# Axial attention over 64 rows: layer-norm rows written by ScalarE, eps on GpSimd, filling products and another order in the last pairs

## The diff under test

- From step 4 on, the normalised rows are written by ScalarE: four activations (`xn = xg * rstd + shift`), one for each image row, put between the second gate and the first q copy of a step. GpSimd computes the factor and the offset in columns of four; its two passes over 128x512 elements (`layer_norm`) remain for steps 1 to 3 only.
- eps is added to the variance by GpSimd, and VectorE's `ln_variance` is gone. VectorE's `ln_combine` stands earlier in the step, before `combine_max`. GpSimd's `residual` stands later in the step.
- In the last step VectorE gates the attention before `find_max` and not after it, and TensorE gets filling products (`warm_up`) around the two transposes of the maximum: four before and two after each.
- The last pair's output goes to a buffer of its own (`last_y`, in `xg`), so that its residual doesn't wait for the store of pair 29.

```diff
@@ -44,8 +44,10 @@
 Q_PARTS = (0, 1, 0, 1)
 K_PARTS = (2, 2, 3, 3)
 WARM_UPS = (2, 6, 4, 3)
+END_WARM_UPS = 4
 FIRST_GN = 2
 STRIP_STEPS = 2
+FIRST_ACT = 4
 SUB = P // DIM_HEAD
 
 
@@ -93,6 +95,10 @@
         gmean = sb("gmean", [P, P])
         rowsel = sb("rowsel", [P, QUADS, PAIR * HG, P], BF16)
         minus_half = sb("minus_half", [P, ROWS])
+        eps_cols = sb("eps_cols", [P, ROWS])
+        minus_one = sb("minus_one", [P, ROWS])
+        ln_neg = sb("ln_neg", [P, ROWS])
+        ln_shift = sb("ln_shift", [P, 2, ROWS])
         ch_stats = sb("ch_stats", [P, STEPS, 6])
         ch_mv = sb("ch_mv", [P, 2])
         ch_dev = sb("ch_dev", [P, 4])
...
@@ -254,6 +264,7 @@
         out_bank = sum_ps[:, 1]
         last_attn = work_a[:].rearrange("p (g t) -> p g t", g=HG)
         last_sums = work_b[:, 0:P]
+        last_y = xg[:, 0, 0:PAIR]
 
         def gn_of_channels(i, rows=(gn_row[:, 0], gn_row[:, 1])):
             return rows[i].rearrange("p (a c) -> p a c", a=1).to_broadcast([P, ROWS, C])
@@ -289,9 +300,10 @@
                         sp.wait_ge(qk_lo, 4 * it - 4)
                     copy_stack(sp, b, slot, r, stacked[b])
 
-            def store(pair, buf):
+            def store(pair, buf, source=None):
+                source = y_sb[:, buf] if source is None else source
                 sp.wait_ge(y_rdy, pair + 1)
-                sp.dma_start(out_rows[:, bass.ds(PAIR * pair, PAIR), :], y_sb[:, buf]).then_inc(y_stored[buf], 16)
+                sp.dma_start(out_rows[:, bass.ds(PAIR * pair, PAIR), :], source).then_inc(y_stored[buf], 16)
 
             def step(it, b):
                 if from_step(it, STRIP_STEPS - 1) and has_next(it):
@@ -302,8 +314,9 @@
                     store(2 * it - 2, 0)
 
             steps_of(sp, step)
-            for pair in (2 * STEPS - 3, 2 * STEPS - 2, 2 * STEPS - 1):
+            for pair in (2 * STEPS - 3, 2 * STEPS - 2):
                 store(pair, pair % 2)
+            store(2 * STEPS - 1, 1, last_y)
             for buf in range(2):
                 sp.wait_ge(y_stored[buf], 16 * (H // PAIR // 2))
 
@@ -315,6 +328,8 @@
             nc.gpsimd.affine_select(out=ident[:], in_=ident[:], compare_op=ALU.not_equal, fill=1.0, base=0,
                                     pattern=[[-1, P]], channel_multiplier=1).then_inc(ident_ready, 1)
             nc.gpsimd.memset(minus_half[:], -0.5)
+            nc.gpsimd.memset(eps_cols[:], EPS)
+            nc.gpsimd.memset(minus_one[:], -1.0)
             nc.gpsimd.memset(rowsel[:], 1.0)
             nc.gpsimd.memset(gmean[:], 1.0 / GC).then_inc(consts_zeroed, 1)
             pool.wait_ge(consts_zeroed, 2)
@@ -347,8 +362,19 @@
                 wscale_pow, 1)
             w_lower(0, VG_COLS)
 
+            def ln_scale_shift(it, b):
+                pool.wait_ge(ln_mv_ready, it + 1)
+                nc.gpsimd.tensor_tensor(ln_rstd[:, b], ln_mv[:, b, :, 1], eps_cols[:], ALU.add).then_inc(ln_tail, 1)
+                nc.gpsimd.tensor_tensor(ln_neg[:], ln_mv[:, b, :, 0], minus_one[:], ALU.mult)
+                pool.wait_ge(ln_tail, 2 * it - 2 * FIRST_ACT + 1)
+                nc.gpsimd.tensor_tensor(ln_rstd[:, b], ln_rstd[:, b], minus_half[:], ALU.pow).then_inc(ln_tail, 1)
+                pool.wait_ge(ln_tail, 2 * it - 2 * FIRST_ACT + 2)
+                nc.gpsimd.tensor_tensor(ln_shift[:, b], ln_neg[:], ln_rstd[:, b], ALU.mult).then_inc(shift_ready, 1)
+
             def group_norm(it, b):
                 rows = bass.ds(ROWS * it, ROWS)
+                if from_step(it, FIRST_ACT + 2):
+                    pool.wait_ge(act_xn, it - FIRST_ACT - 1)
                 nc.gpsimd.tensor_tensor(xg[:, b], x_sb[:, rows, :], gn_of_channels(0), ALU.mult).then_inc(xg_part, 1)
                 pool.wait_ge(xg_part, it - FIRST_GN + 1)
                 nc.gpsimd.tensor_tensor(xg[:, b], xg[:, b], gn_of_channels(1), ALU.add).then_inc(xg_ready, 1)
@@ -361,7 +387,9 @@
 
             def ln_scale(it, b):
                 pool.wait_ge(ln_mv_ready, it + 1)
-                nc.gpsimd.tensor_tensor(ln_rstd[:, b], ln_mv[:, b, :, 1], minus_half[:], ALU.pow).then_inc(ln_pool, 1)
+                nc.gpsimd.tensor_tensor(ln_rstd[:, b], ln_mv[:, b, :, 1], eps_cols[:], ALU.add).then_inc(ln_eps, 1)
+                pool.wait_ge(ln_eps, it + 1)
+                nc.gpsimd.tensor_tensor(ln_rstd[:, b], ln_rstd[:, b], minus_half[:], ALU.pow).then_inc(ln_pool, 1)
 
             def layer_norm(it, b):
                 ln_scale(it, b)
@@ -401,14 +429,16 @@
                 if from_step(it, 1) and has_next(it):
                     for j in range(2):
                         lower_part(it + 1, 1 - b, 1, j)
-                if from_step(it, 2):
-                    residual(it)
+                if from_step(it, 1) and has_third(it):
+                    ln_scale_shift(it + 3, 1 - b)
                 if has_fourth(it):
                     group_norm(it + 4, b)
                 if has_second(it):
                     xt_lower(it + 2, b)
-                if has_third(it):
-                    layer_norm(it + 3, 1 - b)
+                if is_int(it) and it == 0:
+                    layer_norm(3, 1)
+                if from_step(it, 2):
+                    residual(it)
                 if is_int(it) and it == 1:
                     residual(0)
                     residual(1)
@@ -465,6 +495,14 @@
             def first_upper_part(it, g, j):
                 act.wait_ge(qk_ps, 4 * it + 2 * g + j + 1)
                 nc.scalar.copy(qk_part[:, it, 2 * j, g], strip_qk_banks[it][2 * g + j]).then_inc(qk_hi, 1)
+
+            def normalise(it, b):
+                act.wait_ge(shift_ready, it - FIRST_ACT + 1)
+                act.wait_ge(xt_ps, it - 1)
+                for s in range(ROWS):
+                    done = nc.scalar.activation(xn[:, b, s], xg[:, b, s], ACT.Identity, bias=ln_shift[:, b, s:s + 1],
+                                                scale=ln_rstd[:, b, s:s + 1])
+                done.then_inc(act_xn, 1)
 
             def take_gates(it, b, g):
                 bank = (work_b, work_a)[g]
@@ -554,6 +592,8 @@
                 if second:
                     xt_upper(it + 2, b)
                     take_gates(it, b, 1)
+                    if has_third(it):
+                        normalise(it + 3, 1 - b)
                     take_qk(it + 2, 0, 0)
                     take_qk(it + 2, 0, 1)
                     upper_part(it + 2, b, 0, 0)
@@ -692,12 +732,7 @@
             def ln_combine(it, b):
                 for s in range(ROWS):
                     done = nc.vector.bn_aggr(ln_mv[:, b, s], ln_stats[:, b, s])
-                done.then_inc(ln_bn, 1)
-
-            def ln_variance(it, b):
-                dve.wait_ge(ln_bn, 2 * it + 2)
-                nc.vector.tensor_scalar(ln_mv[:, b, :, 1], ln_mv[:, b, :, 1], EPS, None, ALU.add).then_inc(
-                    ln_mv_ready, 1)
+                done.then_inc(ln_mv_ready, 1)
 
             def find_max(pair, n):
 
@@ -745,14 +780,15 @@
                 to = og[:, pb] if to is None else to[:]
                 nc.vector.tensor_tensor(to, gated[:], inv_sb[:], ALU.mult).then_inc(og_sb, 1)
 
-            def add_residual(it, half, pb, bank=out_bank):
+            def add_residual(it, half, pb, bank=out_bank, to=None):
                 pair = 2 * it + half
                 dve.wait_ge(y_ps, pair + 1)
                 dve.wait_ge(res_ready, it + 1)
-                if not is_int(pair) or pair >= 2:
+                if to is None and (not is_int(pair) or pair >= 2):
                     dve.wait_ge(y_stored[pb], 16 * it)
                 rows = bass.ds(PAIR * pair, PAIR)
-                nc.vector.tensor_tensor(y_sb[:, pb], bank[:, 0:PT].rearrange("p (s c) -> p s c", s=PAIR),
+                to = y_sb[:, pb] if to is None else to
+                nc.vector.tensor_tensor(to, bank[:, 0:PT].rearrange("p (s c) -> p s c", s=PAIR),
                                         x_sb[:, rows, :], ALU.add).then_inc(y_rdy, 1)
...
@@ -773,7 +809,6 @@
             ln_stats_of(0, 0)
             dve.wait_ge(ln_bn, 1)
             ln_combine(0, 0)
-            ln_variance(0, 0)
             powers_of_two()
             dve.wait_ge(ln_mv_ready, 1)
             dve.wait_ge(ln_pool, 1)
...
@@ -817,34 +850,38 @@
                 combine_max(1)
                 cut_xt(2)
                 ln_stats_of(3, 1)
-                dve.wait_ge(ln_bn, 7)
+                dve.wait_ge(ln_bn, 4)
                 ln_combine(3, 1)
-                ln_variance(3, 1)
                 ln_stats_of(4, 0)
 
             def step(it, b):
                 if is_int(it) and it == 0:
                     return first_step()
                 invert(2 * it - 2)
+                if not has_next(it):
+                    gate_attention(it - 1, 1 - b, 0)
                 for n in range(2):
                     find_max(2 * it, n)
-                gate_attention(it - 1, 1 - b, 0)
+                if has_third(it):
+                    dve.wait_ge(ln_bn, it + 4)
```

(35 more changed lines are left out.)

## The computation

```python
# x: (1, 64, 128, 128) f32: 64 image rows of 128 tokens with 128 channels
def reference(x, ln_g, ln_b, Wq, Wkv, Wg, bg, Wo, bo):
    v = group_norm(x, groups=32, eps=1e-5)        # mean, variance over rows, tokens, the group's 4 channels
    mu, var = mean(v, -1), var(v, -1)             # per token
    xf = ((v - mu) * rsqrt(var + 1e-5) * ln_g + ln_b).reshape(64, 128, 128)
    q = (xf @ Wq) * 32 ** -0.5                    # 8 heads of 32
    k, val = split(xf @ Wkv)
    out = softmax(q k^T) val                      # per image row and head, over its 128 tokens
    out = out * sigmoid(xf @ Wg + bg)
    return x + (out @ Wo + bo)
```

## The kernel as it stood

| | |
|---|---|
| median of 3 runs | 302.65 us (302.48 to 302.91) |
| profiled execution | 302.68 us; span 300.9 us, mean granted clock 0.989 |
| busy in the span | TensorE 271.1 us (90%), VectorE 247.2 (82%), GpSimd 197.4 (66%), ScalarE 193.1 (64%) |
| 175.20 to 190.30 us, one step | TensorE 15.04 us busy of 15.10, VectorE 14.03, GpSimd 12.64, ScalarE 12.13; granted clock 1.00 |
| 280 to 290 us, last pairs | TensorE 7.30 us busy of 10.00, VectorE 7.46, ScalarE 2.61, GpSimd 0.00; granted clock 0.83 |
| 290 to 301 us, the end | TensorE 6.78 us busy of 11.00, VectorE 6.12, ScalarE 1.63; granted clock 1.00 |

### One profiled run, no edit

How to read it: one execution, slowest core, us unless ns; L and a number is a source line. 1 busy time by engine, 2 the same in 40 slices (tenths; PEclk the granted TensorE clock), 3 DMA queues, 4 the chain that set the end, 5 groups by cost and what they waited for, 6 DMA issues and landing times.

```text
span 300.9 us, 10723 instructions
## 1 busy us (share of the span) xinstructions
PE 271.1 (90%) x4200; PEld 224.6 (75%) x4200; DVE 247.2 (82%) x544; ACT 193.1 (64%) x288; POOL 197.4 (66%) x178
## 2 busy tenths in 40 slices
PE   2597697699999999999999999999999999999774
PEld 2476475478887878887878787878787888888653
DVE  1398784858899989999999999999999977777684
ACT  0101346675969697878787878787878887866220
POOL 8103384899896969696969696969696856350000
PEclk9997999999999999999999999999999999999799
DMA  5980000007476668575757576766666666676001
GB/s 154 302 198 0 1 2 2 2 13 182 108 169 152 158 161 186 128 173 140 172 142 169 144 166 147 165 149 161 153 159 155 158 160 161 159 168 150 17 20 54
DMA packets 34601, 38.84 MB, mean 129 GB/s; under 512 B 4880, under 2 KB 21904, under 8 KB 34576
## 3 DMA queue, kind: packets, MB, share of 16 engines
q1 hardware_dynamic: 33168, 37.77, 52.8%
q10 hardware_dynamic: 1408, 0.72, 0.8%
HBM read 4.92 MB, written 4.19 MB: 30 GB/s over the span
## 4 chain that ended last, share of the span: by engine, by line
PE 45%; DVE 17%; issue 10%; POOL 8%; SPq 7%; DMA 6%; ACT 5%; ACTq 0%; DVEq 0%; POOLq 0%
PE work_b L921 8%; PE work_a L921 7%; SPq L276 7%; PE score_ps L987 6%; PE sum_ps L1017 6%; PE attn_ps L1032 5%; DVE row_max L707 5%; PE sum_ps L1044 4%; DMA x_sb<-in_x 4%; POOL qk_part L385 3%; ACT probs L488 2%; PE score_ps L1003 2%; DVE ch_stats L651 2%; PE work_a L908 2%; DMA stack<-qk_part 2%
## 5 line engine op out<-in xcount | busy, mean ns | idle before, releaser
L385 POOL TENSOR_TENSOR qk_part<-qk,qk_part 128x512 f16<-128x512 f32 x56 | 64.1, 1166 | 35.6 <-ACT qk_part L463 35.6
L707 DVE TRANSPOSE_TENSOR_REDUCE row_max<-score_ps 128x32 fp32r<-128x1024 f32 x64 | 75.8, 1221 | 7.6 <-PE score_ps L977 4.8
L488 ACT ACTIVATE probs<-score_ps,exp_scale 128x1024 f32<-128x1024 f32 x64 | 67.8, 1112 | 17.7 <-PE score_ps L1003 17.0
L1017 PE MATMUL sum_ps<-probs,sum_cols 128*32 128x128 f32 x992 | 34.4, 280 | 0.0
L1032 PE MATMUL attn_ps<-probs,v_sb 128*32 128x128 f32 x992 | 33.6, 277 | 0.0
L1044 PE MATMUL sum_ps<-wo_sb,og 128*128 128x128 f32 x240 | 32.8, 279 | 0.0
L463 ACT CAST qk_part<-qk 128x512 f16<-128x512 f32 x56 | 32.2, 632 | 0.0
L987 PE MATMUL score_ps<-stack 128*128 128x128 f16 x448 | 30.1, 220 | 1.1 <-DMA stack<-qk_part 1.0
L987 PEld LDWEIGHTS score_ps<-stack 128*128 128x128 f16 x448 | 25.1, 98 | 7.1 <-issue 5.0
L1044 PEld LDWEIGHTS sum_ps<-wo_sb,og 128*128 128x128 f32 x240 | 29.2, 192 | 0.3 <-issue 0.2
L459 ACT COPY qk<-work_b 128x512 f32<-128x512 f32 x28 | 16.4, 587 | 19.1 <-PE work_b L921 19.1
(11 more groups left out here) (157 smaller groups left out, 628.4 us busy)
## 6 DMA issues: line engine op xcount, KB each, us to landing
stack<-qk_part SPq DMA_DIRECT2D x224, 128.0 KB, 2.4
out<-y_sb SPq DMA_DIRECT2D x32, 128.0 KB, 1.9
x_sb<-in_x SPq DMA_DIRECT2D x7, 512.0 KB, 8.2
x_sb<-in_x SPq DMA_DIRECT2D x2, 256.0 KB, 5.8
w_sb<-in_L_conv_Wkv ACTq DMA_DIRECT2D x1, 256.0 KB, 7.6
w_sb<-in_L_conv_Wq ACTq DMA_DIRECT2D x1, 128.0 KB, 6.5
w_sb<-in_L_conv_Wg ACTq DMA_DIRECT2D x1, 128.0 KB, 7.1
wo_sb<-in_L_conv_Wo ACTq DMA_DIRECT2D x1, 128.0 KB, 6.8
```

The lines of the kernel that those rows point to most:

```text
L385: nc.gpsimd.tensor_tensor(qk_part[:, b, 2 * j + 1, g], qk[:, g, j], qk_part[:, b, 2 * j, g], ALU.subtract).then_inc(qk_lo, 1)
L488: nc.scalar.activation(probs[:, pb, HALVES[half]], score_ps[:, HALVES[half]], ACT.Exp, scale=exp_scale[:, 1:2]).then_inc(probs_sb, 1)
L707: nc.vector.tensor_reduce(row_max[:, quads, 0:SUM_BLOCKS], score_ps[:, quads].rearrange("p r k (c t) -> p r (k c) t", c=SUB), AX.X, ALU.ma ...
L1017: done = nc.tensor.matmul(to[q, :], sum_cols[:, k], probs[:, pb, r, k], start=k == 0, stop=k == HEAD_ROWS - 1)
```

## On the chip

The kernel now needs 0.94% less time.

The changed kernel takes 299.25 us (median of 16 executions, 298.49 to 300.95) against 302.56 us of the kernel before beside it (16 executions, 299.88 to 305.35): ratio 0.9906, 95% interval 0.9885 to 0.9928. It is faster by about 1%, where 2.8% was forecast; 294.2 us and the range up to 298.5 us were too low.

The account below looks back on a forecast made before the run. TensorE, nearly full, was taken to wait for VectorE's row maximum, leaving the step TensorE's own work. From 302.65 us, 5.2 us (middle steps) and 3.3 us (end) come off: 294.2 us, range 291.5 to 298.5.

Parts of the forecast that it names:

- The step: Middle steps: TensorE's weight load idles 0.55 us a step for the row maximum; removing eps from VectorE gains 0.43 us a step.
- The number of steps: The 12 steps that prepare a layer norm were to gain: at most 6.6 us, taken as 5.2 us.
- ScalarE's four activations: Ahead of the q and k copies: 0.3 to 0.4 us each, 1.2 to 1.6 us together, nearly fitting 1.3 us idle a step.
- The strongest way to the other side: Activations cost 0.5 us each, ScalarE's chain sets a step 0.5 us longer: 305.4 us; chance of slower 0.06.
- The clock at the end: Sums and attention product at the end: filling products lift the low 1.2 GHz clock, gaining about 1.6 us.
- The fillers' own cost: At the end, the filling products themselves delay 0.6 us, taken off their gain of about 1.6 us.
- The gating: Two pairs at the end: gating of 0.59 us leaves the chain between maximum and its combination, gaining about 0.9 us.
- The last store: At the end, the last residual no longer waits for the earlier store of 1.77 us: about 1.4 us gained.
- The start: The start phase was to change by a few tenths at most.

## Review

### Why the prediction was wrong

The direction was right. The gain was forecast as 8.5 us and is about 3.3 us (302.56 to 299.25 us): 5.2 us were to come from the middle steps and 3.3 us from the end. Stretches below are read in the profiles between VectorE's transposes of the sums, which come at the same place in every step.

- **The step, where the prediction fell.** It took the 0.55 us a step that TensorE's weight load idles for the row maximum as the time to be had, and put 12 steps of 0.43 us into the sum, 5.2 us. The profile of one step showed TensorE 15.04 us busy of 15.10, and that was the better sign. The weight load runs one product ahead, so that 0.23 us of the 0.58 us in front of one transpose were a product under way; the true gap between the products was 0.33 us. Measured: 15.18 us a step before, 14.97 after, 1.7 us over nine steps and 0.1 us in the next two. With the addition of eps moved to GpSimd and nothing else the step is 14.92 us and the chain is nothing but TensorE's products. **The main cause of the small gain is that TensorE's own work already filled the step up to about a quarter of a microsecond.** The same is seen from the other side: with four of the v products of a step left out of the changed kernel, the step fell further, to 14.72 us, until a copy by ScalarE ended the gain.
- **The number of steps.** Twelve were counted, steps 1 to 12, and the gain is seen in nine of them, 4 to 12. With eps moved alone the start with steps 1 to 3 took 109.43 us, against 109.48 us before, and step 3 by itself 15.42 us (94.01 to 109.43 us) against 15.13 us (94.35 to 109.48 us).
- **ScalarE's four activations** were estimated at 1.2 to 1.6 us. They take 1.65 us (165.07 to 166.72 us in one step), close to the estimate, and nearly fit. With one activation for four the step is 14.91 us and not 14.97, so that the other three cost about 0.06 us a step; in the trace the first q copy ends too late for the next product. The Trainium skill, "ScalarE: Activation LUTs", section "What ACT_TABLE_LOAD costs", gives 186 ns and 0.833 ns an element, 93 ns for each column operand and 93 ns of overlap; an estimate by that page is 0.39 us for each of these, and the trace has 0.41 us. The strongest way to the other side, ScalarE's chain setting a longer step (305.4 us), did not come about. Nor is a gain seen from moving the rows from GpSimd to ScalarE: with eps moved alone the step is shorter (14.92 us). No run moved the rows alone.
- **The clock at the end: right in size.** The low clock in the last pairs cost 1.67 us in the profile before (sums and attention of one pair 1.93 and 1.62 us instead of 1.01 and 0.87), forecast 1.6. But it isn't low there in every execution, so a median holds less. Without the filling products the changed kernel takes 300.47 us, with them 299.25: 1.2 us.
- **The fillers' own cost** was put at 0.6 us. Fillers and gating order lengthen two pairs by 0.82 us when the clock stays up (13.42 us with eps moved alone, 14.24 us changed).
- **The gating** was to give 0.9 us, and gives about 0.1. From VectorE's start on a pair's maximum to TensorE's shift it is 3.55 us with the gate behind the maximum (282.21 to 285.76 us with eps moved alone) and 3.48 us with it ahead (283.18 to 286.66 us in the changed kernel without fillers). Behind the maximum, VectorE would otherwise wait for TensorE's transpose of it (0.34 us): the gate stood mostly in the shadow of that.
- **The last store** was to give 1.4 us, and gives 0.9: from the transpose of the sums of the last but one pair (at 290.63 us before, 288.93 us after) to the end of the span it is 10.27 us before and 9.37 us after. The last output product now stands ahead of the last residual in the chain, where the store of 1.77 us did before.
- **The start** was to change by a few tenths at most, and no cost of the change is seen in it: the first mark comes at 108.33 us with the changed start (without the filling products) and at 108.63 us with the start of before (with the changed end alone). It varies by itself, to 109.48 us in the profile before and 110.44 us in the profile after, where the granted clock was 0.90 between 55 and 72 us.

Taken alone, eps on GpSimd gives a ratio of 0.9948 (301.35 us) and the end, with its filling products, its gating order and the last output's own buffer, 0.9946 (300.82 us, 2.1 us less than the kernel before beside it, where 3.3 us were forecast). Their product is 0.989, and the changed kernel has 0.9906 (0.9885 to 0.9928): nothing is left that the rows on ScalarE would have to have given.

### What to carry to other kernels

Read a wait of TensorE from the starts of its products, not from the idle time of its weight load, which runs ahead; where the matmul row is full from end to end, time taken off another engine can give back only the gap between two product starts. Before counting an operation that leaves a chain, look at what ran in parallel with it: here a gate of 0.59 us hid most of the wait for a transpose of 0.34 us. Look in which steps a gain arrives: here nine of the twelve that lost the operation became shorter. Filling products are judged over many executions, with the granted clock of each, since one profile may or may not have the low clock.

### What was not expected of the hardware

VectorE's addition of eps to 128x4 elements took 0.17 us at best and 0.85 us in the median. In the kernel before it was long (0.84 to 1.06 us) twelve times of sixteen, and each time it ended 0.03 to 0.04 us after a GpSimd pass over 128x512 elements that was under way when it started (timeline of one step, and the line's instructions, min/median/max ns):

```profile
177.39 1.35 POOL L354 TENSOR_TENSOR xg<-xg,gn_row 128x512 f32<-128x512 f32 x1
```

```profile
177.92 0.85 DVE L699 TENSOR_SCALAR ln_mv<-ln_mv 128x4 f32<-128x4 f32 x1
```

```profile
L699 DVE TENSOR_SCALAR ln_mv<-ln_mv x16: 169/846/1065, 30.7 to 237.8; 128x4 f32<-128x4 f32 x16
```

GpSimd's pass ends at 178.74 us, VectorE's small operation at 178.77 us. The cut of `xt`, of the same kind, took between 0.42 and 1.45 us in the changed kernel. The Trainium skill, "SBUF — State Buffer", section "Who interferes with whom", says that VectorE's tensor_scalar can take a port pair that it shares with GpSimd, and that whoever comes second waits for the whole instruction of the other; these rows agree. So moving this addition gave VectorE 0.85 us a step, for 0.20 us on GpSimd; only TensorE's full row kept it from being worth more.
